# A graph-attention layer with its slots written out, two PSUM banks per graph for attention, and the x1 transposes a slot later

### What is the reference?

```python
q, k, v = split_heads(x @ wq + bq), split_heads(x @ wk + bk), split_heads(x @ wv + bv)   # 8 heads of 48
scores = jnp.einsum('bhqd,bhkd->bhqk', q, k) * scaling + attn_bias[:, None, :, :]
attn = jax.nn.softmax(scores, axis=-1)
ctx = jnp.einsum('bhij,bhjd->bhid', attn, v).transpose(0, 2, 1, 3).reshape(b, n, d)
x1 = _rmsnorm(x + ctx @ wo + bo, alpha1, gamma1)
ff = jax.nn.silu(x1 @ w1 + b1) @ w2 + b2                                                # 1536 wide
x2 = _rmsnorm(x1 + ff, alpha2, gamma2)
out = _layernorm(x + x2, axis=-1)
```

### What does the change do?

- The hardware loop is gone: all 68 slots are written out.
- Each graph of a pair has a two-bank PSUM tensor of its own, `ps_att[b]`, which holds first its scores, then its transposed probabilities, then its context. `ps_rows` and `ctxT` are doubled also.
- On TensorE the two scores runs stand next to each other, and so do the two runs of transposed probabilities, the two context runs and the two output products.
- The transposes of x1 move from the end of slot t to the middle of slot t+1, behind the transposed probabilities and ahead of the value product. They wait for the keys having left `ps_work[0]` (`qk_ready[2]`).
- ScalarE does both graphs' exponentials ahead of the two sums of squares; VectorE does both biases and maxima first, and takes the keys out after both layer norms. GpSimd begins a slot once the first scores are done.
- The column vectors are loaded after six weight pieces, the row vectors after nine, and the weight pieces are loaded and split at fewer points. In slot 2 the projections stand ahead of the attention.

```diff
-        ctxT = sb("ctxT", [P, 2, kd, P], F32R)
+        ctxT = sb("ctxT", [P, PAIR, 2, kd, P], F32R)
...
-        ps_scores = ps("ps_scores", HEADS * P)
-        ps_probsT = ps("ps_probsT", HEADS * P)
-        ps_ctx = ps("ps_ctx", 512)
-        ps_rows = ps("ps_rows", 512)
+        ps_att = [ps("ps_att0", HEADS * P), ps("ps_att1", HEADS * P)]
+        ps_rows = [ps("ps_rows0", 512), ps("ps_rows1", 512)]
...
-        vectors_loaded = sem("vectors_loaded")
+        cols_loaded = sem("cols_loaded")
+        rows_loaded = sem("rows_loaded")
...
-        def run_slots(engine, slot):
-            for t in range(loop_from):
+        def run_slots(slot):
+            for t in range(slots):
                 slot(t, t % 2)
-            with engine.Fori(loop_from // UNROLL, loop_to // UNROLL) as turn:
-                for i in range(UNROLL):
-                    slot(turn * UNROLL + i, i % 2)
-            for t in range(loop_to, slots):
-                slot(t, t % 2)
 
         def group_rows(ap, g):
 
...
             load_x(0)
-            for n in range(STAGE_SLOTS):
+            for n in range(wv_from):
                 load_weights(n)
             for col, src in ((bq_col, bq), (bk_col, bk), (b1_col, b1)):
-                sp.dma_start(col[:], src.rearrange("(c p) -> p c", p=P)).then_inc(vectors_loaded, 16)
+                sp.dma_start(col[:], src.rearrange("(c p) -> p c", p=P)).then_inc(cols_loaded, 16)
+            for n in range(wv_from, wo_from):
+                load_weights(n)
             for i, row in enumerate((bo, bv, b2, alpha1, gamma1, alpha2, gamma2)):
-                sp.dma_start(rows[:, i, :], row.partition_broadcast(P)).then_inc(vectors_loaded, 16)
+                sp.dma_start(rows[:, i, :], row.partition_broadcast(P)).then_inc(rows_loaded, 16)
...
+                if live(g_attn):
+                    pool.wait_ge(scores_done[0], through(g_attn))
...
+                if live(g_ff1):
+                    for i in range(2):
+                        pool.wait_ge(x1T_done[i], through(g_ff1))
+                    pool.tensor_tensor(x1[:, 1 - parity], x1[:, 1 - parity], row(B2),
+                                       ALU.add).then_inc(x1_b2_ready, 1)
                 if live(g_attn):
                     for b in range(PAIR):
                         inverse_root(b, sum_sq1[:, b:b + 1], sq1_ready, g_attn, 1.0 / d, RMS_EPS,
                                      mean_sq1, ms1_ready, inv_rms1, rms1_ready)
-                    for i in range(2):
-                        pool.wait_ge(x1T_done[i], through(g_attn))
-                    pool.tensor_tensor(x1[:, parity], x1[:, parity], row(B2),
-                                       ALU.add).then_inc(x1_b2_ready, 1)
...
             def scores(g, b):
                 if b == 0:
                     pe.wait_ge(qk_moved, through(g, 16 * len(moves)))
-                    if live(g - 1):
-                        pe.wait_ge(scores_biased[PAIR - 1], through(g - 1))
-                else:
-                    pe.wait_ge(scores_biased[b - 1], through(g))
+                if live(g - 1):
+                    pe.wait_ge(ctx_lo[b], through(g - 1))
                 for head in range(HEADS):
                     c, p0 = head // 2, head % 2 * HALF
                     at = place(head) * P
-                    mm = pe.matmul(ps_scores[:, at:at + P],
+                    mm = pe.matmul(ps_att[b][:, at:at + P],
...
             def transpose_probs(g, b):
                 pe.wait_ge(probs_ready[b], through(g, 2))
-
-                if b:
-                    pe.wait_ge(probsT_ready[b - 1], through(g))
-                else:
-                    if live(g - 1):
-                        pe.wait_ge(probsT_ready[PAIR - 1], through(g - 1))
                 for head in range(HEADS):
-                    mm = pe.transpose(ps_probsT[:, head * P:(head + 1) * P], probs[:, b, head, :], ident[:])
+                    mm = pe.transpose(ps_att[b][:, head * P:(head + 1) * P], probs[:, b, head, :], ident[:])
                 mm.then_inc(probsT_done[b], 1)
...
             def context(g, b):
                 pe.wait_ge(probsT_ready[b], through(g))
                 pe.wait_ge(v_ready[b], through(g))
 
-                if b:
-                    pe.wait_ge(ctx_lo[b - 1], through(g))
-                else:
-                    if live(g - 1):
-                        pe.wait_ge(x1T_lo[1], through(g - 1))
-                    if live(g + LAG_ATTN - 1):
-                        pe.wait_ge(xT_lo[1], through(g + LAG_ATTN - 1))
-
 
                 for side in range(2):
                     for pair in range(hp):
...
-                transpose_rows(ps_ctx, x1[:, parity], (2,), x1T_done[1])
+                if live(g + LAG_FF1 - LAG_PROJ):
+                    pe.wait_ge(qk_ready[2], through(g + LAG_FF1 - LAG_PROJ))
+                elif live(g - 1):
+                    pe.wait_ge(silu_ready[fc // 2 - 2], through(g - 1))
+                transpose_rows(ps_work[0], x1[:, 1 - parity], (0, 1), x1T_done[0])
+
+                if live(g - LAG_FF2 + LAG_FF1):
+                    pe.wait_ge(res2_ready[1], through(g - LAG_FF2 + LAG_FF1))
+                transpose_rows(ps_rows[1], x1[:, 1 - parity], (2,), x1T_done[1])
...
             def slot_program(t, parity):
                 g_proj, g_attn, g_ff1, g_ff2 = t - LAG_PROJ, t - LAG_ATTN, t - LAG_FF1, t - LAG_FF2
-                if live(g_attn):
-                    scores(g_attn, 0)
+                early = t == LAG_ATTN
+                if early:
+                    project_qk(g_proj)
+                if live(g_attn):
+                    for b in range(PAIR):
+                        scores(g_attn, b)
+                if early:
+                    for b in range(PAIR):
+                        project_v(g_proj, b)
                 if live(g_ff2):
-                    if static(t) and t == LAG_FF2:
+                    if t == LAG_FF2:
                         pe.wait_ge(weight_split, len(units))
-                    down(g_ff2, 0)
-                if live(g_attn):
-                    scores(g_attn, 1)
-                if live(g_ff2):
-                    down(g_ff2, 1)
-                if live(g_attn):
-                    transpose_probs(g_attn, 0)
-                if live(g_proj):
+                    for b in range(PAIR):
+                        down(g_ff2, b)
+                if live(g_proj) and not early:
                     project_qk(g_proj)
                 if live(g_attn):
-                    context(g_attn, 0)
-                    transpose_probs(g_attn, 1)
-                if live(g_proj):
+                    for b in range(PAIR):
+                        transpose_probs(g_attn, b)
+                if live(g_ff1):
+                    transpose_x1(g_ff1, parity)
+                if live(g_proj) and not early:
                     project_v(g_proj, 0)
                 if live(g_attn):
-                    if static(t) and t == LAG_ATTN:
+                    for b in range(PAIR):
+                        context(g_attn, b)
+                if live(g_proj) and not early:
+                    project_v(g_proj, 1)
+                if live(g_attn):
+                    if t == LAG_ATTN:
                         pe.wait_ge(weight_split, out_units)
-                    output_product(g_attn, 0)
-                    context(g_attn, 1)
-                if live(g_proj):
-                    project_v(g_proj, 1)
+                    for b in range(PAIR):
+                        output_product(g_attn, b)
                 if live(t):
-                    transpose_x(t, 0)
-                if live(g_attn):
-                    output_product(g_attn, 1)
-                if live(t):
-                    transpose_x(t, 1)
+                    for i in range(2):
+                        transpose_x(t, i)
                 if live(g_ff1):
-                    if static(t) and t == LAG_FF1:
+                    if t == LAG_FF1:
                         pe.wait_ge(weight_split, up_units)
                     up(g_ff1)
-                if live(g_attn):
-                    transpose_x1(g_attn, parity)
 
...
-                if live(g_attn):
-                    exponentials(g_attn, 0)
...
+                if live(g_attn):
+                    for b in range(PAIR):
+                        exponentials(g_attn, b)
                 if live(g_ff2):
                     sum_of_squares(g_ff2, 0, y[:, 0, :], res2_ready, sum_sq2, sq2_ready)
                 if live(g_attn):
-                    exponentials(g_attn, 1)
...
                 if live(g_ff2):
                     sum_of_squares(g_ff2, 1, y[:, 1, :], res2_ready, sum_sq2, sq2_ready)
-                if live(g_attn):
-                    probsT_out(g_attn, 0)
-                    weights_hi(t, 2)
-                if live(g_proj):
-                    queries_out(g_proj)
-                if live(g_attn):
-                    context_hi(g_attn, 0)
-                    probsT_out(g_attn, 1)
```

(159 more changed lines are left out.)

163 lines of the change are left out of this document (63 added, 100 removed).

### What did one profiled run look like?

One profiled execution on the slowest core, in us unless ns is written; L12 is line 12 of the kernel. 1 busy time (PEld: TensorE's weight loads), 2 busy tenths in 40 slices (PEclk: granted clock), 3 DMA queues, 4 the chain that ended last, 5 costly groups with the idle time before them and its releaser, 6 DMA issues.

```text
span 3066.6 us, 64046 instructions
## 1 busy us (share of the span) xinstructions
PE 2987.2 (97%) x25216; PEld 2884.2 (94%) x25216; DVE 2054.8 (67%) x3621; ACT 1444.9 (47%) x4262; POOL 768.3 (25%) x968
## 2 busy tenths in 40 slices
PE   5999999999999999999999999999999999999997
PEld 5999999999999999999999999999999999999997
DVE  4676676766766766666766667667676676666775
ACT  4554554444445444444444445444454454444542
POOL 1122222222222222222222222222222222222222
PEclk7999999999999999999999999999999999999999
DMA  5212212112112122121121121211211212112110
GB/s 152 77 37 63 66 35 66 54 46 66 48 52 66 36 65 61 39 66 51 49 66 41 59 66 34 66 52 48 66 45 55 66 35 66 55 45 66 49 39 26
DMA packets 155434, 171.86 MB, mean 56 GB/s; under 512 B 18608, under 2 KB 155184, under 8 KB 155184
## 3 DMA queue, kind: packets, MB, share of 16 engines
q1 hardware_dynamic: 155184, 167.91, 18.7%
HBM read 92.35 MB, written 25.17 MB: 38 GB/s over the span
## 4 chain that ended last, share of the span: by engine, by line
PE 96%; issue 1%; DVE 1%; SPq 0%; ACT 0%; DMA 0%; POOL 0%; POOLq 0%; DVEq 0%; ACTq 0%
PE ps_work L429 47%; PE ps_rows L514 27%; PE ps_rows L429 6%; PE ps_scores L443 5%; PE ps_probsT L458 4%; PE ps_ctx L477 2%; PE ps_ctx L481 2%; PE ps_work L551 2%; PE ps_ctx L551 1%; DMA stage<-in_L_gnn_wv 0%; DVE probs L781 0%; SPq L362 0%; SPq L325 0%; DVE probs L794 0%; DVE neg_max L785 0%
## 5 line engine op out<-in xcount | busy, mean ns | idle before, releaser
L514 PE MATMUL ps_rows<-w_s,h 128*128 128x384 f32 x4608 | 845.5, 342 | 1.5 <-DVE y L862 1.5
L429 PE MATMUL ps_work<-x1T,w_s 128*128 128x256 f32 x6912 | 844.6, 283 | 0.2 <-ACT h_raw L708 0.2
L429 PEld LDWEIGHTS ps_work<-x1T,w_s 128*128 128x128 f32 x6912 | 832.9, 188 | 0.4 <-ACT h_raw L708 0.4
L514 PEld LDWEIGHTS ps_rows<-w_s,h 128*128 128x128 f32 x4608 | 804.8, 190 | 17.9 <-DVE y L862 2.1
L658 ACT ACTIVATE probs<-probs,neg_max 128x128 f32<-128x128 f32 x1024 | 396.3, 389 | 385.7 <-DVE neg_max L785 385.7
L708 ACT ACTIVATE h_raw<-ps_work,b_col 128x256 f32<-128x256 f32 x768 | 322.5, 471 | 428.7 <-PE ps_work L429 419.2
L851 DVE CAST h<-h_raw 128x512 fp32r<-128x512 f32 x384 | 262.3, 683 | 287.5 <-ACT h_raw L708 287.4
L853 DVE TENSOR_TENSOR h<-h_raw,h 128x512 fp32r<-128x512 f32 x384 | 363.3, 946 | 13.2
L388 POOL TENSOR_SCALAR mean_sq<-sum_sq 128x1 f32<-128x1 f32 x256 | 54.8, 214 | 1192.2 <-ACT squares L665 1192.2
L416 POOL TENSOR_TENSOR x<-x,rows 128x768 f32<-128x768 f32 x64 | 116.3, 1817 | 695.6 <-PE ps_ctx L551 695.6
L429 PE MATMUL ps_work<-wv_s,xT 128*128 128x384 f32 x1152 | 236.0, 349 | 0.0
(11 more groups left out here) (74 smaller groups left out, 3596.5 us busy)
## 6 DMA issues: line engine op xcount, KB each, us to landing
qk<-qk_flat SPq DMA_DIRECT2D x384, 96.0 KB, 2.4
x_in<-in_x SPq DMA_DIRECT2D x64, 384.0 KB, 3.2
x_res<-in_x SPq DMA_DIRECT2D x64, 384.0 KB, 4.1
x_last<-in_x SPq DMA_DIRECT2D x64, 384.0 KB, 3.2
out<-y SPq DMA_DIRECT2D x64, 384.0 KB, 2.5
bias<-in_adj SPq DMA_DIRECT2D x64, 128.0 KB, 3.9
qk<-qk_flat SPq DMA_DIRECT2D x128, 64.0 KB, 2.1
stage<-in_L_gnn_w SPq DMA_DIRECT2D x24, 192.0 KB, 3.1
```

The source lines that it names most:

```text
L429: mm = pe.matmul(ps_out, stationary(sta), moving(mov), start=(i == 0), stop=(i == n - 1))
L514: mm = pe.matmul(ps_rows[:, 0:d], h[:, sta, m, b * P:(b + 1) * P], w2_s[:, mov, m, :], start=(m == 0 and i == 0), stop=(m == fc - 1 and i ...
```

### How fast was the old version?

| | |
|---|---|
| time, median of 3 runs | 3079.78 us (3071.53 to 3080.21) |
| profiled execution, its own time and its span | 3068.44 us, 3066.6 us |
| TensorE busy | 2987.2 us (97%) |
| TensorE weight loads busy | 2884.2 us |
| VectorE / ScalarE / GpSimd busy | 2054.8 / 1444.9 / 768.3 us |
| chain that ended last | TensorE 96%, issue 1%, VectorE 1% |
| mean granted TensorE clock | 0.987 of full |
| TensorE busy in the first 50 us, the next 50 us | 25.95 us at granted clock 0.77, 39.13 us at 0.82 |
| TensorE busy, 150 to 300 us (slots written out) | 150.00 us |
| TensorE busy, 2992 to 3067 us | 58.89 us |

### What was expected?

TensorE was taken to bound the kernel, busy 97% of the span. From 3080 us, 28 (loop), 32 (shapes) and 6 (start-up) off, 18 (keys' wait) added: 3032 us, 8 times in 10 between 2998 and 3105.

### Did it help?

Run time went down by 2.8%.

| | before | after |
|---|---|---|
| time, median (range, runs) | 3075.66 us (3065.69 to 3080.21, 4) | 2987.49 us (2986.62 to 2988.56, 4) |
| ratio after / before, 95% interval | | 0.9723 (0.9704 to 0.9742) |
| span of the profiled execution | 3066.6 us | 2986.8 us |
| TensorE weight loads busy | 2884.2 us | 2874.6 us |
| mean granted TensorE clock | 0.987 | 0.991 |

The kernel is 88 us faster (3075.66 - 2987.49), and its runs lie within 2 us of each other, where those of before spread over 15 us.

A forecast was written before the change was run, and what follows sets the result against it.

The forecast's parts named there:

- two main gains: On TensorE: 27.7 us from removing the loop's turns and 32 us from fewer changes between matmul shapes.
- That TensorE bounds the kernel and only its gaps count: TensorE is busy 97% of the span, so only its own gaps, its start-up and new waits count.
- The loop: Each loop turn costs TensorE about 2.1 us before the first scores run; removing it saves 27.7 us in all.
- Changes of matmul shape: Paired runs save two or three changes between full-size and 48-row or 32-column matmuls: 0.5 us per slot, 32 us.
- The keys' wait: The x1 transposes wait some 0.3 us per slot for keys that leave after both layer norms: 18 us added.
- about 1.5 us more room: VectorE gains about 1.5 us if its last split finishes before GpSimd's additions, leaving the queries' wait nearly nil.
- The strongest way to the other side: GpSimd keeps VectorE's last split stretched; some 60 slots stall 1.8 us or so instead of 0.3; about 3120 us.
- both feared waits: Third projection group waits for queries 1.1 us late, x1 transposes for keys 0.8 us late, in each slot.
- Start-up: Vectors loaded later give back some 6 us of the 35 us TensorE idles in its first 100 us.

### Why the prediction missed: the gains were under-sized, the forecast wait did not come, and the end was left out

The forecast was 3032 us with a range down to 2998; the kernel took 2987.49 us. Its direction and the mechanisms of its two main gains were right; their sizes were not, and the wait that it added did not come. The main cause of the outcome has two parts of about equal size: without the hardware loop the kernel before alone takes 3024.9 us instead of 3072.51, and the rest, 37 us, comes from each slot being 0.75 us shorter, 61 times, less 9 us given back at the two ends of the program. The forecast lay 44.5 us too high: 7.5 us because it started from 3080 us where the kernel before had a median of 3072.51 in the later set of runs, 19.6 for the loop (28 instead of 47.6), 13.3 for the matmul shapes (32 instead of 45.3) and 18 for the wait, against which stand 7.8 us at the start and 7.5 at the end that it had too low.

**That TensorE bounds the kernel and only its gaps count: right.** Between start-up and end the kernel after has no wait of TensorE that returns with the slots, and its slots are 45.42 or 45.43 us, but for one of 45.75 and the last, of 44.74, which has no x to transpose.

**The loop, forecast at 28 us: right mechanism, size too small.** The forecast took the 27.7 us of waits in front of the scores and stopped there. The profiled execution of the kernel before has 28.6 us in the slots that end a turn, and 15.7 us more in nine of the 13 slots behind them, where the granted clock over the first 5 us was 0.50 to 0.66 of full (1.2 GHz for all or most of that time, 2.4 GHz for the rest). Writing out the slots and changing nothing else took away 44.1 us of the 61 slots' stretch (2860.0 to 2815.9) and 47.6 us of the median. The loop was also what made the runs differ: 3062.78 to 3076.74 us with it, 3023.79 to 3025.49 without. The mean granted clock of whole runs goes with it: 0.989 in the run of 3062.78 us, 0.984 in that of 3076.74. Behind the other four pauses of the same execution the granted clock was 1.00, and the slots there took 46.16 to 46.18 us as they should. The Trainium skill, "TensorE: Matmul & The Clock Gate", section "What's actually happening", says that the array gets half its clock pulses once it has been idle and all of them once it has been busy; the trace shows these two levels, the lower one behind nine of the 13 pauses. The forecast term should have been read from the slot behind the pause as well, by comparing slot lengths rather than by summing listed waits.

**Changes of matmul shape, forecast at 0.5 us per slot and 32 us: right mechanism, under-sized.** Pairing took away four changes per slot, one into and one out of the 48-row scores and one into and one out of the 32-column context. The slot went from 46.17 to 45.42 us, 0.75 us, and 45.3 us over 61 slots. The step that failed is the count: the forecast had two or three changes at the 0.20 to 0.25 us that the weight-load rows list as idle, where four go, at 0.19 us each. Putting the scores apart again brought the 0.25 us gap back and made scores and second product 0.40 us longer (14.40 to 14.80); putting the context runs apart made the slot 0.34 us longer (45.43 to 45.77) and the kernel 3008.77 us. Together these are 0.74 us, all of what a slot lost. In both the two graphs kept banks of their own, so the gain is not that of a bank waited for. And float32 transposes of full 128x128 shape, put apart among fp32r products, showed no gap at all and cost 0.1 us per slot at most, so the data type alone does not make the gap. That was shown with transposes; that float32 products of full shape are as cheap is not shown. The Trainium skill, "TensorEngine Tiling (Array Packing)", section "Key Properties", says that a change of tiling mode drains TensorE. That the 48-row and 32-column matmuls run in such modes no row here shows; if they do, a change costs about 0.2 us by these runs.

**The keys' wait, forecast at 0.3 us per slot and 18 us: did not come.** The keys leave PSUM 0.16 us before the x1 transposes start (1501.45 and 1501.61 in one slot), and the queries 0.9 us before the third group of the query and key products, which reuses their bank, is due. The forecast gave VectorE about 1.5 us more room; it got 1.9, as the next paragraph shows. The margin is real but thin: with one run of transposed probabilities moved from behind the query and key products to ahead of them, the x1 transposes waited 0.40 us in each slot and the kernel took 3014.28 us.

**The strongest way to the other side, 3120 us: its condition held and its outcome did not.** VectorE's last split stayed stretched beside GpSimd's addition (2.20 us instead of 0.69), but the cast ahead of it had escaped (0.43 us, 2.00 before), and the split of x1's transposes had moved away from there; GpSimd's first addition, which now waits for the first scores, began 1.25 us into the slot (1480.31 - 1479.06). So the first bias addition began 3.56 us into the slot (1482.62 - 1479.06), where it was 5.44 us before (1478.43 - 1472.99). What the forecast did not see is what that margin hangs on: with the second scores run moved behind the first graph's second product, ScalarE idles for 1.98 us between the exponentials, both feared waits appear (0.84 and 0.70 us in a slot) and the kernel takes 3112.01 us, where the kernel before took 3072.51. The pairing of the scores thus does more than save two changes of shape: it starts the second graph's softmax early enough for the order of the other engines.

**Start-up, forecast at 6 us less: wrong, and the end was not considered.** The later loading of the vectors did bring the first transposes of slot 1 forward (29.2 to 22.9 us), but then the third projection group waits for the queries, 9.9 us in the next slot, where ScalarE first splits weight pieces as they land, and 11.8 us in the one behind, where it first does both graphs' exponentials. The first full slot starts at 116.3 us, against 114.5 us in the kernel before with its slots written out. The end is 7.5 us longer (99.9 and 92.4 us). There the x1 transposes, now a slot later, have no projection work beside them, and this is how the last group's look:
```profile
2943.58 0.20 PEld L522 LDWEIGHTS ps_rows<-ident,x 128*128 128x128 f32 x2 [0.45 <-DVE y L845]
2951.08 9.02 PEld L412 LDWEIGHTS ps_work<-x1T,w_s 128*128 128x128 f32 x63 [7.30 <-DVE x1T L812]
```
The weight loads wait 7.3 us (the matmuls 7.1) for VectorE, which finishes the norms of the group ahead before it splits x1's transposes; and from 2951 to 2966 us the granted clock is 0.89. All listed waits of the matmuls in this stretch add up to 12.7 us, against 6.1 in the kernel before with its slots written out, so they are 6.6 of the 7.5 us. The forecast had no term for the end: a stage moved into the next slot is exposed in the slots that have little else.

**The sum with the measured sizes:** 3024.9 (before, written out) - 45.3 (61 slots of 0.75 us less) + 1.8 (start) + 7.5 (end) = 2988.9 us; measured were 2987.49. The remaining 1.4 us is not accounted for; the two medians come from two sets of runs.

### What carries over to other kernels?

On a kernel bound by TensorE, measure a recurring pause by the distance between like points of consecutive rounds, since the listed wait (28 us here) leaves out the lower clock behind it (another 16 us) and the spread of the runs that goes with it. Put runs of matmuls with the same stationary shape side by side: each change into or out of a narrower shape cost about 0.2 us here, also where each run had banks of its own, while full-shape float32 transposes among fp32r products cost 0.05 us per change at most. And when runs are reordered, look at which copies out of PSUM the order had covered: moving one 0.9 us run of transposes uncovered a wait of 0.4 us per slot, and parting two scores runs uncovered 1.5 us.

### What did the runs show that was not expected?

- A TensorE pause of about 2 to 2.5 us was followed by a lowered clock at nine of thirteen turns of one execution and not at the other four; the work around it was the same, and the slots behind a lowered clock took 1.53 to 3.02 us longer. The length of the pause does not tell them apart: the shortest (2.12 us without weight loads) was followed by a lowered clock, and of the two longest (2.76 us each) one was and one was not. What decides it stays open.
- A change of shape is only partly visible as listed idle time: the scores runs apart cost 0.40 us, of which the weight-load rows list 0.25 us in front of the run; 0.12 us more lies behind it unlisted.
- VectorE's float32 split with both operands in SBUF takes 2.20 us beside a GpSimd addition and 0.69 us otherwise, while its bias addition, which reads PSUM, takes 1.21 us beside one and 1.22 or 1.23 us without. The Trainium skill, "SBUF — State Buffer", section "SBUF: two separate sides", describes one shared pair of ports that one of the two engines holds for a whole instruction; the trace agrees: a cast that began beside a GpSimd addition took 2.00 us, and one that began 0.27 us ahead of the addition took 0.43.
